# Partition-major x and small weights, and four product tiles per token tile in the opening of a Mamba layer

### What is the reference?

```python
proj = einsum('bld,pd->blp', x, in_proj_w)      # p = 4096 gate + 6144 hbc + 64 dt
gate, hbc, dt = split(proj)
xBC = silu(causal_conv4(hbc) + conv_bias)       # x 4096, B 8*128, C 8*128
dt_p = softplus(dt + dt_bias); dA = exp(dt_p * -exp(A_log))
state = state * dA + dt_p * x * B ; y = C . state + D * x      # over 2048 tokens
yn = group_rmsnorm(y) * norm_weight * silu(gate)
h = layernorm(x + yn @ out_proj_w.T)
logits = h @ gate_w.T + expert_bias; one_hot = top1(logits)
out = layernorm(h + h @ W_up.T + (one_hot * (h @ lora_A.T)) @ lora_B)
```

### What does the change do?

x is stored by the host as (token tile, quarter) blocks of 128 partitions by 8 x 512 values, so that one DMA with one row of 4096 values per partition brings a quarter of a token tile: 16 DMAs in place of 128. The dt weights, and the gate and LoRA-A weights of the head (zeros between them included), are stored by partition as one 128 x 2048 block each. The reloads of x for the residual still read 512 values per partition. Four product tiles instead of three are computed for each token tile in the opening; for token tiles 1 and 2 all four go quarter by quarter, for 0 and 3 three do and the fourth follows whole. Product tile 4 gets a place of its own for its weights, in the tables' memory, and ScalarE waits for its last product before it writes the first exponential there.

```diff
-    xt = din("xt", DM, L)
-    win_t = din("win_t", 81 * 128, DM)
+    xt = din("xt", NT * 4 * 128, 8 * TT)
+    win_t = din("win_t", 80 * 128, DM)
+    wdt_in = din("wdt_in", 128, 32 * 64)
...
+    def xrows(tt, dc):
+
+        return bass.AP(xt, ((tt * 4 + dc // 8) * 128 * 8 + dc % 8) * TT, [[8 * TT, 128], [1, TT]])
...
-    w_extra = [bfv(O_XBC + 5 * 4096, 4096), bfv(O_XBC + 3 * 4096, 4096)]
+    w_extra = [bfv(O_XBC + 5 * 4096, 4096), bfv(O_XBC + 3 * 4096, 4096), bfv(O_XBC + 7 * 4096, 4096)]
...
-    order = [(i, it) for it in range(NT) for i in range(3)] + [(i, it) for i in range(3, 78) for it in range(NT)]
+    order = [(i, it) for it in range(NT) for i in range(4)] + [(i, it) for i in range(4, 78) for it in range(NT)]
...
-    bank_of = [m % 6 if m < 3 * NT else m % 2 for m in range(NM)]
+    bank_of = [m % 6 if m < 4 * NT else m % 2 for m in range(NM)]
...
-        return i - 4 if i < 6 else i - 2
+        return {5: 1, 6: 0}.get(i, i - 2)
...
-    steps = [(12.0 * it + 3 * r + i / 2, 0, ("mm", m_of[i, it], r)) for it in range(NT) for r in range(4)
-             for i in range(3)]
-    steps += [(4.0 * m + r, 0, ("mm", m, r)) for m in range(3 * NT, NM) for r in range(4)]
+    steps = []
+    for it in range(NT):
+        beside = 4 if 0 < it < NT - 1 else 3
+        steps += [(16.0 * it + beside * r + i / 2, 0, ("mm", m_of[i, it], r)) for r in range(4) for i in range(beside)]
+        steps += [(16.0 * it + 12 + r, 0, ("mm", m_of[i, it], r)) for i in range(beside, 4) for r in range(4)]
+    steps += [(4.0 * m + r, 0, ("mm", m, r)) for m in range(4 * NT, NM) for r in range(4)]
...
             elif kind == "T1":
                 e.wait_ge(VB.sem, VB.at(0, "L"))
+                e.wait_ge(p_mm, m_last[4] + 1)
                 e.activation(t_eL, t_L, AF.Exp).then_inc(AB.sem, 1)
...
-        e.dma_start(bfap(O_T[0], [[64, 32], [1, 64]]),
-                    bass.AP(win_t, 80 * 128 * DM, [[DM, 128], [128, 32], [1, 64]])).then_inc(d_wdt, 16)
+        e.dma_start(wdt, rows(wdt_in, 2048, 0, 128, 0, 2048)).then_inc(d_wdt, 16)
...
-            for dc in range(32):
-                e.dma_start(xsl(it, dc), rows(xt, L, dc * 128, 128, it * TT, TT)).then_inc(d_x[it][dc // 8], 16)
+            for q in range(4):
+                e.dma_start(bfv(O_BIG + it * 32768 + q * 8192, 8 * TT),
+                            rows(xt, 8 * TT, (it * 4 + q) * 128, 128, 0, 8 * TT)).then_inc(d_x[it][q], 16)
...
-            if it == NT - 2:
+            if it == 0:
                 load_tile(3)
+            if it == NT - 1:
+                load_tile(4)
...
-        e.memset(ag, 0.0).then_inc(g_ag, 1)
...
-        e.wait_ge(g_ag, 1)
-        e.dma_start(bfap(O_AG, [[64, 32], [1, 4]]),
-                    bass.AP(gwT, 0, [[4, 128], [128 * 4, 32], [1, 4]])).then_inc(d_ag, 16)
-        e.dma_start(bfap(O_AG + 64, [[64, 32], [1, 32]]),
-                    bass.AP(loraA_T, 0, [[32, 128], [128 * 32, 32], [1, 32]])).then_inc(d_ag, 16)
+        e.dma_start(ag, rows(ag_in, 2048, 0, 128, 0, 2048)).then_inc(d_ag, 16)
```

More of the change, by code:

```diff
@@ L90, in build_mamba @@
     nw_in = din("nw_in", 128, 32)
-    gwT = din("gwT", DM, 4)
+    ag_in = din("ag_in", 128, 32 * 64)
     ebias = din("ebias", 1, 4)
-    loraA_T = din("loraA_T", DM, 32)
     loraB_st = din("loraB_st", 32, DM)
@@ L146, in build_mamba @@
     O_XDT = O_C + 4032
-    crow = [f32v(O_XBC + 28672 + 256 * i, n, 0, 1) for i, n in enumerate((64, 64, 64, 4))]
+    crow = [f32v(O_XBC + 36864 + 256 * i, n, 0, 1) for i, n in enumerate((64, 64, 64, 4))]
     crep = [f32v(O_NEGA, 64), f32v(O_DTB, 64), f32v(O_DREP, 64), eb_rep]
@@ L257, in build_mamba @@
     d_wdt, d_tst = sem("d_wdt"), sem("d_tst")
-    d_wx = [sem(f"d_wx{i}") for i in range(2)]
+    d_wx = [sem(f"d_wx{i}") for i in range(3)]
     d_w = [sem(f"d_w{i}") for i in range(2)]
@@ L304, in build_mamba @@
     a_stp = sem("a_stp")
-    v_sub, g_h, v_h, a_h, g_ag = sem("v_sub"), sem("g_h"), sem("v_h"), sem("a_h"), sem("g_ag")
+    v_sub, g_h, v_h, a_h = sem("v_sub"), sem("g_h"), sem("v_h"), sem("a_h")
     PH = Steps(sem("p_head"), "z lgT ohT sel")
@@ L326, in build_mamba @@
     bank = [PSE, PSG, PSB, PSC, PSD, PSF]
-    bank_of = [m % 6 if m < 3 * NT else m % 2 for m in range(NM)]
+    bank_of = [m % 6 if m < 4 * NT else m % 2 for m in range(NM)]
     before = {m: max((k for k in range(m) if bank_of[k] == bank_of[m]), default=None) for m in range(NM)}
     def wtile(i):
-        return w_extra[i - 2] if i in (2, 3) else wbf[i % 2]
+        return w_extra[i - 2] if i in (2, 3, 4) else wbf[i % 2]
     def w_sem(i):
-        return (d_wx[i - 2], 16) if i in (2, 3) else (d_w[i % 2], 16 * max(i // 2, 1))
+        return (d_wx[i - 2], 16) if i in (2, 3, 4) else (d_w[i % 2], 16 * (1 if i < 2 else (i - 1) // 2))
     def w_before(i):
-        return i - 4 if i < 6 else i - 2
+        return {5: 1, 6: 0}.get(i, i - 2)
     m_of = {key: m for m, key in enumerate(order)}
@@ L352, in build_mamba @@
     t_unit = [t_first + 14 + (4.0 * NM - t_first - 46) / NU * u for u in range(NU)]
-    steps = [(12.0 * it + 3 * r + i / 2, 0, ("mm", m_of[i, it], r)) for it in range(NT) for r in range(4)
-             for i in range(3)]
-    steps += [(4.0 * m + r, 0, ("mm", m, r)) for m in range(3 * NT, NM) for r in range(4)]
+    steps = []
[4 more added lines that the diff above has]
+    steps += [(4.0 * m + r, 0, ("mm", m, r)) for m in range(4 * NT, NM) for r in range(4)]
     steps += [(4.0 * m + 4, -1, ("ev", m)) for m in range(NM)]
-    steps += [(4.0 * m_last[w_before(i)] + 5, 1, ("w", i)) for i in range(4, 80)]
+    steps += [(4.0 * m_last[w_before(i)] + 5, 1, ("w", i)) for i in range(5, 80)]
     t_tab = 4.0 * (4 * NT + 1)
@@ L591, in load_res @@
                 e.wait_ge(d_lo[j % 4], 16 * (j // 4 + 1))
-            e.dma_start(xs[G % 3], rows((xt, h1f_sp)[mat], L, oc * 128, 128, tt * TT, TT)).then_inc(d_xs[G % 3], 16)
+            src = xrows(tt, oc) if mat == 0 else rows(h1f_sp, L, oc * 128, 128, tt * TT, TT)
+            e.dma_start(xs[G % 3], src).then_inc(d_xs[G % 3], 16)
         def load_ln(j):
@@ L651, in pe_prog @@
                 if i == 0:
-                    e.wait_ge(d_x[it][r], 16 * 8)
+                    e.wait_ge(d_x[it][r], 16)
                 if r == 0:
@@ L675, in pe_prog @@
                 e.wait_ge(a_dt, NT)
-                e.wait_ge(v_ev, 3 * NT)
+                e.wait_ge(v_ev, 4 * NT)
                 for w, ps in ((triu, (PSA, PSB)), (ones128, (PSC, PSD))):
@@ L764, in pe_prog @@
                 e.wait_ge(a_h, 32 * (t + 1))
-                e.wait_ge(d_ag, 32)
+                e.wait_ge(d_ag, 16)
                 e.wait_ge(d_bst, 16)
@@ L1299, in tile_w, with tile_k, tile_x @@
     return np.ascontiguousarray(r.reshape(ntile * 128, 4096))
+def tile_k(w):
+    n = w.shape[1]
+    return np.ascontiguousarray(w.reshape(32, 128, n).transpose(1, 0, 2).reshape(128, 32 * n))
+def tile_x(x):
+    r = x.reshape(-1, 512, 4, 8, 128).transpose(0, 2, 4, 3, 1)
+    return np.ascontiguousarray(r.reshape(-1, 8 * 512))
 def make_consts():
@@ L1322 @@
     common = dict(
-        win_t=tile_w(a["L0_attn_in_proj_w"].T, 81),
+        win_t=tile_w(a["L0_attn_in_proj_w"][:80 * 128].T, 80),
+        wdt_in=tile_k(a["L0_attn_in_proj_w"][80 * 128:].T),
         wout_t=tile_w(a["L0_attn_out_proj_w"].T, 32),
@@ L1331 @@
         nw_in=np.ascontiguousarray(a["L0_attn_norm_weight"].reshape(32, 128).T),
-        gwT=np.ascontiguousarray(a["L0_ffn_gate_w"].T),
+        ag_in=tile_k(np.concatenate([a["L0_ffn_gate_w"].T, np.zeros((DM, 28), np.float32),
+                                     a["L0_ffn_lora_A"].reshape(32, DM).T], axis=1)),
         ebias=a["L0_ffn_expert_bias"].reshape(1, 4),
-        loraA_T=np.ascontiguousarray(a["L0_ffn_lora_A"].reshape(32, DM).T),
         loraB_st=np.ascontiguousarray(a["L0_ffn_lora_B"].transpose(0, 2, 1).reshape(32, DM)),
@@ L1338 @@
     nc = build_mamba(L)
-    in_maps = [dict(common, xt=np.ascontiguousarray(x[b].T)) for b in range(B)]
+    in_maps = [dict(common, xt=tile_x(x[b])) for b in range(B)]
     res = run_bass_kernel_spmd(nc, in_maps, core_ids=list(range(B)))
```

### What did one profiled run look like?

How to read it: one execution, slowest core, us unless ns; L and a number is a source line. 1 busy time by engine, 2 the same in 40 slices (tenths; PEclk the granted TensorE clock), 3 DMA queues, 4 the chain that set the end, 5 groups by cost and what they waited for, 6 DMA issues and landing times.

```text
span 4570.3 us, 72344 instructions; the slowest of 8 cores (4550.9 to 4570.3 us)
## 1 busy us (share of the span) xinstructions
PE 4359.3 (95%) x22962; PEld 2062.7 (45%) x23412; DVE 2321.9 (51%) x3493; ACT 1464.1 (32%) x2589; POOL 1695.7 (37%) x1617
## 2 busy tenths in 40 slices
PE   4899999999999999999999779999999999999996
PEld 2444544444544454454445324444444444444442
DVE  0147676676766767676676244433332333233344
ACT  0025555545455554555544221112111111110000
POOL 6014434343443433434334311113443344324455
PEclk9999999999999999999999889999999999999998
DMA  9645556555556555555533898867886676569885
GB/s 123 109 94 109 109 94 111 110 99 104 109 97 111 101 104 112 104 103 109 108 68 67 188 151 196 199 172 225 237 237 182 205 232 222 191 204 276 286 268 191
DMA packets 410047, 698.68 MB, mean 153 GB/s; under 512 B 121512, under 2 KB 256808, under 8 KB 379560
## 3 DMA queue, kind: packets, MB, share of 16 engines
q1 hardware_dynamic: 296680, 399.30, 32.6%
q0 software_dynamic: 48480, 177.26, 24.9%
q10 hardware_dynamic: 64512, 117.47, 7.2%
HBM read 667.66 MB, written 245.42 MB: 200 GB/s over the span
## 4 chain that ended last, share of the span: by engine, by line
PE 49%; DVE 16%; ACT 15%; issue 9%; DMA 4%; POOL 4%; SPq 2%; DVEq 1%; ACTq 1%; another core or an unknown queue 0%; POOLq 0%
PE PS L750 35%; PE PS L660 11%; DVE AR L1003 9%; ACT L865 3%; POOL AR L1241 3%; ACT L840 3%; ACT AR L800 2%; ACT AR L863 2%; DVE AR L1046 2%; DVE AR L1043 2%; SPq L497 2%; DVE AR L1034 1%; ACT AR L849 1%; DMA AR<-xt 1%; ACT AR L840 1%
## 5 line engine op out<-in xcount | busy, mean ns | idle before, releaser
L660 PE MATMUL PS<-AR 128*128 128x512 bf16 x9960 | 2214.0, 380 | 79.8 <-DMA AR<-xt 65.0
L750 PE MATMUL PS<-AR 128*128 128x512 bf16 x8022 | 1800.5, 381 | 70.2 <-DVE AR L1069 42.1
L660 PEld LDWEIGHTS PS<-AR 128*128 128x128 bf16 x10240 | 998.2, 98 | 1236.9 <-issue 86.7
L750 PEld LDWEIGHTS PS<-AR 128*128 128x128 bf16 x8192 | 792.0, 98 | 1043.3 <-issue 118.2
L1003 DVE SCALAR_TENSOR_TENSOR AR<-AR 128x256 f32<-128x256 bf16 x1152 | 714.8, 627 | 179.6 <-ACT AR L800 95.9
L1269 POOL TENSOR_TENSOR AR<-AR 128x512 f32<-128x512 f32 x248 | 362.8, 1463 | 1138.0 <-ACT AR L900 1138.0
L1100 DVE TENSOR_TENSOR AR<-PS,AR 128x512 f32<-128x512 f32 x256 | 177.0, 691 | 1048.5 <-PE PS L750 1035.6
L900 ACT ACTIVATE AR<-AR 128x512 f32<-128x512 f32 x256 | 161.3, 630 | 1237.9 <-DVE AR L1100 1237.7
L1241 POOL TENSOR_TENSOR AR<-AR 128x512 f32<-128x512 f32 x128 | 162.1, 1266 | 834.5 <-DVE AR L1046 834.5
L941 DVE CAST AR<-PS 128x512 bf16<-128x512 f32 x320 | 218.1, 682 | 280.3 <-PE PS L660 280.2
L1212 POOL TENSOR_TENSOR AR<-AR 128x512 bf16<-128x512 bf16 x128 | 133.3, 1041 | 511.2 <-ACT AR L849 511.2
(11 more groups left out here) (121 smaller groups left out, 2932.9 us busy)
## 6 DMA issues: line engine op xcount, KB each, us to landing
AR<-win_t POOLq DMA_DIRECT2D x80, 1024.0 KB, 8.5
AR<-wu_bf SPq DMA_DIRECT2D x75, 1024.0 KB, 7.1
AR<-wo_bf SPq DMA_DIRECT2D x64, 1024.0 KB, 7.5
wo_bf<-wout_t POOLq DMA_DIRECT2D x32, 1024.0 KB, 16.2
wu_bf<-wup_t POOLq DMA_DIRECT2D x32, 1024.0 KB, 15.9
AR<-xt SPq DMA_DIRECT2D x128, 256.0 KB, 7.2
r_sp<-AR ACTq DMA_DIRECT2D x128, 256.0 KB, 7.0
AR<-r_sp SPq DMA_DIRECT2D x128, 256.0 KB, 7.3
```

The lines of the kernel that those rows point to most:

```text
L660: mm = e.matmul(ps[0:128, 0:TT], wtile(i)[:, dc * 128:(dc + 1) * 128], xsl(it, dc), start=(dc == 0), stop=(dc == 31))
L750: mm = e.matmul(ps[0:128, 0:TT], w2(tile_of[G], dc), ysl(tt, dc), start=(dc == 0 and mat == 0), stop=(dc == 31))
```

### How fast was the old version?

| what | value |
|---|---|
| median of 3 runs | 4632.35 us (4566.68 to 5432.74) |
| the profiled execution | 4571.81 us |
| its slowest core's span | 4570.3 us |
| TensorE matmuls busy | 4359.3 us, 95% |
| VectorE / ScalarE / GpSimd busy | 51% / 32% / 37% |
| granted TensorE clock, mean of each core | 0.985 to 0.987 |
| GpSimd's (software) DMA queue | 48480 packets, 177.26 MB, 24.9% of 16 engines |
| slices of 114 us in which TensorE is below 90% | the first two and two at about 2500 to 2750 us |

### What happened to the run time?

Run time stayed within half a per cent, up by 0.19%.

The changed kernel takes 4584.58 us against 4573.78 us (medians of 13 executions each); the ratio is 1.0019, 95% interval 1.0010 to 1.0028: 0.2% slower, some 9 us, where 35 us less were forecast.

A forecast was written before the change was run, and what follows sets the result against it. TensorE's waits for x were taken to bound the opening: 32 to 42 us gained, 4 lost to ScalarE's held exponentials, perhaps 3 back from the head's weights. The profiled 4,572 us becomes about 4,537, range 4,512 to 4,600.

The forecast's parts named there:

- What is gained here should reach the end: After the opening TensorE is nearly always busy, so the opening's gain of 32 to 42 us should shorten the whole kernel.
- The forecast's way to a slower kernel: Longer rows on eight cores gain nothing; lower clock or shifted weight loads return 40 us or more as waits: 4,585 us.
- The opening without that wait: Opening's sixteen products, done at 213.3 us before, forecast to end at 171 to 181 us: 32 to 42 us gained.
- if TensorE binds: Opening, x faster: first matmul near 33, 126 us of work, some 12 us of gaps and half-clock matmuls: 171 us.
- if long rows move x no faster: Opening: last quarter of x near 165 us, then quarter groups (5.2), dt (3.9) and one product (6.9): 181 us.
- The 126 us of work: TensorE's work in the opening after a first matmul near 33 us, in the case where x moves faster.
- x no faster or faster: Opening's two cases: x at about 8.4 us per 1 MB as before, ending at 181 us, or faster, 171 us.
- The dt weights: Opening: saving their 4,096 short pieces gains some 6 of their 11.7 us to landing.
- ScalarE's new wait: Exponentials held until product tile 4 is done; three of 1.1 us and two VectorE steps of 1.2 us: 4 us lost.
- The head's weights: In the head, weights land without 8,192 tiny pieces: perhaps 3 us back.

### Why was the prediction wrong?

**The main cause.** The gain was made and lost again inside the first 220 us. TensorE stood once for 52.2 us, from 106.7 to 159.0 us, because VectorE could not empty PSUM; VectorE waited 85.4 us for the first store of the spilled projection to land; and that store was behind a fill of 6,144 runs of 8 bytes in SyncE's queue, which landed at 157.8 us in place of 89.6. The mark used below is the first fp32 matmul of the recurrence's tables, ahead of which all these kernels do the same nineteen products. With the fill alone moved to ScalarE's queue it comes at 189.8 us in place of 242.1, and the whole takes 0.9924 of the kernel before (0.9889 to 0.9959), some 35 us less.

**The step that failed.** The forecast let TensorE be held in the opening only by x and by its own work, and put the wait for the evacuation of PSUM at nothing, without a reason. The path from PSUM through four buffers to the spill was left out; it cost 52.2 us. Its rows stood in the trace of the kernel before: the 48 KB fill with 67.3 us to landing, and stores that begin at 82 us. Only the timing of that kernel hid the fill. "What is gained here should reach the end" therefore rested on a gain that was not there: the sixteen products that the opening brings forward end at 219.8 us, where the forecast had 171 to 181 and the kernel before has 213.3. The forecast's way to a slower kernel looked for the loss in the clock, in long rows that gain nothing and in later weight loads; it was in none of them.

**Why the fill became slow.** Two things changed for it: it is issued at 6 us in place of 22, and it runs beside rows of x that are 8 KB long as they are written, in place of 1 KB. With x in short rows and the fill still issued at 4.4 us it landed in 85.4 us and nothing stalled; with x in long rows it took 151.5 us. The packets say why. Between 40 and 60 us, 2,086 packets of the fill passed beside 2,085 packets of GpSimd's queue in the kernel before, and 443 beside 443 in the changed one; over half of the fill, 3,181 packets, passed between 140 and 150 us, as the loads ran out. The Trainium skill (DMA: Bandwidth & Descriptors, Queues, rings and completion order) says that a DMA engine takes turns between the queues at packet granularity. The traces agree: the counts are equal, and with the fill on ScalarE's queue, beside the same long rows, it took 158.4 us.

**The opening without that wait** was forecast at 171 us for the sixteen products if TensorE binds and at 181 if long rows move x no faster. With the fill on ScalarE's queue they ended at 167.4 (160.5 and one product of 6.9). The 126 us of work came out (110 for the products and 16 for the dt groups); two errors beside it partly cancel, as the first product began at 37.6 us and not near 33, and gaps took 4 us and not 12. With x in short rows and the fill ahead of the stores, as in the kernel before, they ended at 188.0, 7 us past the forecast. With the fill on ScalarE's queue the opening gained 46 us (213.3 to 167.4) where 42 were forecast at most, and the whole gained some 35, with an interval of 19 to 51 us. That this equals the 35 us of the forecast is in part luck: of the 11 us lost behind the opening, 3.5 are the new wait below, and the rest is not located.

**x no faster or faster.** The forecast took 8.4 us for each 1,024 KB as the rate of short rows and hoped for the long ones. It was mis-split. With four products and short rows, putting the fill off brought the mark from 210.5 to 195.0 us; making the rows long brought it on to 187.5. The tiny packets cost short rows more than their length did: x in short rows moved at 104 to 117 GB/s beside the fill and at 160 to 165 without it. The two cures overlap: with long rows first, the mark came from 210.5 to 189.8, and putting the fill off gave 2.3 us more.

**The dt weights** as one block landed in 8.4 us in place of 11.7, and the first product came at 37.2 us in place of 44.6, where 33 was forecast. With the block but x in short rows and the fill as slow as before it came at 41.1 us, so the block gave about 3.5 us where some 6 were forecast.

**ScalarE's new wait** was priced at 4 us. TensorE's wait before the next table group grew from 0.4 to 3.9 us, about as priced.

**The head's weights** were to give back 3 us. They land in 13.7 us in place of 28.1, and TensorE's wait for the gated y around them is 35.7 in place of 42.1 us. But with x in long rows alone and the head's weights as before (26.6 us to landing) the same wait was 33.8 us. So that fall can't be put down to them, and no run shows a gain of theirs.

**The clock** fell to half (0.50, the 1.2 GHz level) while TensorE stood, and the 104 matmuls behind the stall took 24.0 us, against 22.6 for as many in the next stretch: 1.4 us. The denser opening itself ran at 1.00.

**The balance.** The mark is 6.4 us later (242.1 against 235.6), the table wait adds 3.5: about 10 us, and the measured loss is 9 (1.0019 of 4574).

### What carries over to other kernels?

When loads are made larger or earlier, look at what shares the DMA engines with them and at what stands behind it in the same queue: a transfer of thousands of tiny runs, which held up no store beside small packets, can hold every store behind it for as long as the large loads last. Price the whole loop of an opening, with PSUM evacuation, its buffers and their stores, and not just load and matmul. Put fills that are needed late behind the stores that are needed early, or on another queue.

### What did the runs show of the hardware?

- A fill of 48 KB in 6,144 runs took 67 to 85 us beside x in rows of 1 KB and 144 to 158 us beside rows of 8 KB, the latter on either of two queues; issued behind the opening's sixteen stores it took 19.9 and 21.2 us.
- While two queues had work, as many packets of one passed as of the other, whatever their size: 2,086 of the fill beside 2,085 of GpSimd's queue in 20 us with short rows of x, 443 beside 443 with long ones.
- The harm goes both ways: beside that fill, from 30 to 70 us, with x in short rows, a core moved between 93 and 117 GB/s (93 is the kernel before from 50 to 70 us) where it moved 158 to 165 without the fill; with long rows it moved 159 to 170 beside the fill and 171 to 174 without it.
- A DMA issue is not always short: a store of 128 rows occupied SyncE's queue for 91.9 us while the fill ahead of it was unfinished, and for 84.3 us in the kernel with long rows alone, against a median of 0.32 us. The hold ended before the fill landed (150.4 against 157.8 us), and in the kernel before a store issued 7.5 us ahead of the fill's landing was not held.
- Stores of 1 KB rows land in 6.5 to 7.9 us (medians) beside short rows of x and in 16.8 to 19.4 beside long ones. The Trainium skill (DMA: Bandwidth & Descriptors, Issuing engines are not separate DMA queues) says that queues of several engines share the same 16 DMA engines and that using more of them saves only issue time. Of the bandwidth the traces say the same: 163 GB/s at 70 to 90 us with the fill on SyncE's queue and with it on ScalarE's. What the other queue gave here, 52 us, came from the stores no longer standing behind the fill.
